# Expert weights cast straight to fp32r in the opening, biases in two fp32r terms, later pooled sums and a swap sent in pieces

**Profiler page.** One profiled execution on the slowest core, in us unless ns is written; L12 is line 12 of the kernel. 1 busy time (PEld: TensorE's weight loads), 2 busy tenths in 40 slices (PEclk: granted clock), 3 DMA queues, 4 the chain that ended last, 5 costly groups with the idle time before them and its releaser, 6 DMA issues.

```text
span 189.2 us, 4746 instructions
## 1 busy us (share of the span) xinstructions
PE 164.3 (87%) x1912; PEld 110.5 (58%) x1912; DVE 137.1 (72%) x250; ACT 99.8 (53%) x171; POOL 77.6 (41%) x73
## 2 busy tenths in 40 slices
PE   7799599697749988799699989899999999999940
PEld 4353134345537777668587867686657657667720
DVE  2325987996987984899678968455758857967970
ACT  2012125657828785569588897754463582662000
POOL 7602604434686634638968833333031230330200
PEclk9999969999975999999999999999999999999995
DMA  1999940074140034000100000000000000000010
GB/s 22 322 363 378 337 92 0 12 198 131 65 103 0 5 82 129 0 3 3 41 3 0 5 3 3 2 3 0 0 20 13 11 19 8 20 19 11 13 24 17
DMA packets 16564, 11.73 MB, mean 62 GB/s; under 512 B 10235, under 2 KB 16539, under 8 KB 16542
## 3 DMA queue, kind: packets, MB, share of 16 engines
q1 hardware_dynamic: 14846, 11.06, 20.0%
q10 hardware_dynamic: 1696, 0.37, 0.9%
HBM read 10.22 MB, written 0.82 MB: 58 GB/s over the span
## 4 chain that ended last, share of the span: by engine, by line
PE 58%; DVE 16%; ACT 8%; issue 6%; DMA 6%; SPq 2%; POOL 1%; DVEq 0%; ACTq 0%; POOLq 0%
PE bank L1019 14%; PE bank L866 5%; PE bank L916 5%; PE bank L893 5%; PE bank L905 4%; PE bank L879 4%; DVE hT L622 4%; PE bank L842 3%; DMA x_sb<-in_x_dram 3%; ACT GXall L454 3%; PE bank L930 3%; DVE ysel L771 3%; PE bank L805 2%; PE bank L813 2%; DVE x_sb L768 2%
## 5 line engine op out<-in xcount | busy, mean ns | idle before, releaser
L363 POOL TENSOR_TENSOR Ex<-Ex,rrec 128x752 f32<-128x752 f32 x16 | 23.2, 1450 | 29.0 <-DVE rrec L669 28.8
L409 POOL TENSOR_TENSOR h_fine<-x_sb,h_coarse 128x752 fp32r<-128x752 f32 x8 | 14.4, 1802 | 42.2 <-DVE gate L760 23.9
L768 DVE TENSOR_TENSOR x_sb<-bank,gate 128x512 f32<-128x512 f32 x24 | 16.5, 689 | 11.0 <-PE bank L1020 10.9
L1019 PE MATMUL bank<-wd_coarse,h_coarse 128*128 128x512 f32 x48 | 22.7, 473 | 0.0
L667 DVE TENSOR_REDUCE rsum<-Ex 128x16 f32<-128x752 f32 x16 | 14.9, 933 | 6.7 <-ACT Ex L459 6.5
L454 ACT COPY GXall<-bank 128x504 f32<-128x504 f32 x32 | 17.0, 588 | 4.7 <-PE bank L866 4.7
L1019 PE MATMUL bank<-wd_coarse,h_fine 128*128 128x512 f32 x48 | 19.0, 395 | 0.0
L1019 PE MATMUL bank<-wd_fine,h_coarse 128*128 128x512 f32 x48 | 18.9, 394 | 0.0
L879 PE MATMUL bank<-GXall,XQ 64*64 64x188 f32 x256 | 14.1, 335 | 5.2 <-DVE Ex L659 3.7
L459 ACT ACTIVATE Ex<-Ex 128x752 f32<-128x752 f32 x16 | 13.4, 835 | 8.6 <-DVE Ex L659 8.6
L893 PE MATMUL bank<-ident,Ex 111*128 111x111 f32 x128 | 16.3, 272 | 1.8 <-ACT C L471 1.8
(11 more groups left out here) (107 smaller groups left out, 311.3 us busy)
## 6 DMA issues: line engine op xcount, KB each, us to landing
x_sb<-in_x_dram SPq DMA_DIRECT2D x8, 750.0 KB, 11.7
wb<-wrows SPq DMA_DIRECT2D x16, 188.0 KB, 3.6
out_dram<-osb SPq DMA_DIRECT2D x46, 11.8 KB
wd_sb<-in_L_ffn_Wd_dram SPq DMA_DIRECT2D x2, 256.0 KB
XQ<-XQ SPq DMA_DIRECT2D x4, 94.0 KB, 2.7
k_sb<-in_L_attn_K_dram ACTq DMA_DIRECT2D x2, 64.0 KB, 4.9
VOg<-in_L_attn_VO_dram ACTq DMA_DIRECT2D x4, 32.0 KB, 6.6
w_sb<-in_L_ffn_W_dram SPq DMA_DIRECT2D x2, 64.0 KB
```

Source lines behind the costliest of these rows:

```text
L363: pool.tensor_tensor(v, v, rrec[k % 2][:, :].unsqueeze(2).to_broadcast([P, 16, NW]), ALU.mult).then_inc(s_pn, 1)
L768: link(dve, nc.vector.tensor_tensor(z[:, j % 2, :, :], psY[j].rearrange("p (c e) -> p c e", e=E), gate[:, 2 * j + b2, :].unsqueeze(1).to_b ...
L1019: mm(psY[j], h[t % 2][:, c, t0:t0 + P], w[:, c, :], start=(c == 0 and i == 0), stop=False)
```

**Timings so far.**

| What | Before |
|---|---|
| median of the three timed executions | 195.16 us (188.14 to 195.25) |
| profiled execution, its own time | 190.98 us |
| its span | 189.2 us, mean clock of TensorE 0.96 |
| TensorE (PE) busy | 164.3 us, 87% |
| VectorE (DVE) busy | 137.1 us, 72% |
| ScalarE (ACT) busy | 99.8 us, 53% |
| GpSimd (POOL) busy | 77.6 us, 41% |
| TensorE clock granted, 44 to 58 us and 58 to 70 us | 0.88 and 0.86 |
| TensorE's waits for VectorE's score subtraction (L659), 28 to 130 us | 3.7 us in three, the longest 2.5 us |
| ScalarE's idle time before its copies of G (L454) at 33.25 and 39.72 us | 1.39 and 1.40 us |
| one cast of half the expert weights on ScalarE (L539) | 1.16 us |

**Task.**

```python
# 1. pooling: windows of 8 time points (375 padded to 376 -> 47 windows)
xp = x.reshape(B, F, nw, 8).transpose(0, 2, 3, 1)
weights = softmax(einsum('bwkf,of->bwko', xp, w) + b, axis=2)
h = sum(xp * weights, axis=2)                          # (64, 47, 64)
# 2. attention, 8 heads of rank 32, on the layer norm of h
q = einsum('btd,hrd->bhtr', n, Q);  k = einsum('bud,hrd->bhur', n, K)
attn = softmax(einsum('bhtr,bhur->bhtu', q, k) / sqrt(64))
h = h + einsum('bhtd,hde->bte', einsum('bhtu,bud->bhtd', attn, n), VO)
# 3. one of 8 experts for each token, on the layer norm of h
H = gelu(n2 @ W1 + b1)                                 # 256 wide, exact gelu
probs = softmax(H @ Wg + bg);  e = argmax(probs)
h = h + probs[e] * (H @ Wd[e] + bd[e])
```

**Patch.** The bit mask that cut the expert weights to their high bits on VectorE (L678) is gone. ScalarE casts the weights to fp32r directly, in its list between the copies of the opening, and GpSimd subtracts that cast from the weights. The biases are held in two fp32r terms, made on VectorE in steps 10 and 11, where they had been three bf16 terms made on GpSimd in steps 9 to 13. In VectorE's list the sums of rounds 8 to 11 now stand behind the score subtractions of steps 3 and 4 (the products keep their places), and the centring copy of the second quarter moves to ScalarE. The swaps of the third and fourth quarters are sent first for the rows of their first step, then for the rest, each by two transfers.

```diff
-        ROUNDS = {2: [8], 3: [9, 10], 4: [11], 5: [12], 6: [13], 7: [14], 8: [15]}
+        PRODUCTS = {1: [8], 2: [9, 10], 3: [11], 4: [12], 5: [13], 6: [14], 7: [15]}
+        SUMS = {3: [8, 9], 4: [10, 11], 5: [12], 6: [13], 7: [14], 8: [15]}
...
-        BIAS_AT = {9: 0, 10: 1, 11: 2, 12: 3, 13: 4}
+        BIAS_AT = {10: 0, 11: 1}
         WEIGHTS_AT = 10
-        COARSE_AT = {3: 0, 4: 1}
...
             def swap(q):
                 sp.wait_ge(s_xn, q + 1)
-                for half in range(2):
-                    sp.dma_start(XQ[half * F:half * F + F, q, :, 1, 0:NW],
-                                 XQ[(1 - half) * F:(2 - half) * F, q, :, 0, 0:NW]).then_inc(s_swap[q], 16)
+
+                for lo, hi, landed in ((0, 2, s_swap[q]), (2, QP, s_swaprest[q])):
+                    for half in range(2):
+                        sp.dma_start(XQ[half * F:half * F + F, q, lo:hi, 1, 0:NW],
+                                     XQ[(1 - half) * F:(2 - half) * F, q, lo:hi, 0, 0:NW]).then_inc(landed, 16)
...
             def fine_weights():
-                pool.wait_ge(s_wbits, 1)
+                pool.wait_ge(s_wcoarse, HCH)
                 for c in range(HCH):
-                    pool.tensor_tensor(wd_fine_by_e[:, c], wd_sb[:, c], wd_cut[:, c], ALU.subtract).then_inc(s_wfine, 1)
+                    pool.tensor_tensor(wd_fine_by_e[:, c], wd_sb[:, c], wd_coarse_by_e[:, c], ALU.subtract).then_inc(s_wfine, 1)
...
+            def centred(n):
+                act.wait_ge(s_mean, n + 1)
+                act.wait_ge(s_xn, n)
+                nc.scalar.copy(cen[:, :], psLN(n)).then_inc(s_cen, 1)
+
+            def coarse_weights(c):
+                act.wait_ge(s_fload, FLOADS)
+                nc.scalar.copy(wd_coarse_by_e[:, c], wd_sb[:, c]).then_inc(s_wcoarse, 1)
...
             swapped(0)
+            coarse_weights(0)
             evac_g(0)
             copy_weights(6)
             copy_weights(7)
             evac_g(1)
             exp(0)
+            coarse_weights(1)
             evac_g(2)
+            centred(1)
             spread(1)
...
+            def split_bias(i):
+
+                if i == 0:
+                    dve.wait_ge(s_bdload, 32)
+                    nc.vector.tensor_copy(bd2_by_e[:, :, :], bdrow_by_e).then_inc(s_bd, 1)
+                else:
+                    dve.wait_ge(s_bd, 1)
+                    nc.vector.tensor_tensor(bd2_by_e[32:64], bdrow_by_e[32:64], bd2_by_e[32:64], ALU.subtract).then_inc(s_bd, 1)
...
-            def coarse_bits():
-                dve.wait_ge(s_fload, FLOADS)
-                nc.vector.tensor_scalar(wd_bits[:, :], wd_sb[:, :, :, :].rearrange("p c e f -> p (c e f)").bitcast(I32),
-                                        COARSE, None, ALU.bitwise_and).then_inc(s_wbits, 1)
...
             row_sum(0)
-            centred(1)
             max_sub(1)
             scale(1)
             row_sum(1)
             max_sub(2)
-            coarse_bits()
-            window_sum(8)
             for i in range(3, NSTEP + 1):
                 if i in MEAN_AT:
                     centred(MEAN_AT[i])
                 if live(i - 1):
                     row_sum(i - 1)
-                for n in ROUNDS.get(i, []):
-                    window_sum(n)
+                if i >= 5:
+                    for n in SUMS.get(i, []):
+                        window_sum(n)
                 if live(i):
                     max_sub(i)
+                if i < 5:
+
+                    for n in SUMS[i]:
+                        window_sum(n)
+                if i in BIAS_AT:
+                    split_bias(BIAS_AT[i])
...
                 if k % QS == 0:
                     pe.wait_ge(s_xn, q + 1)
                     pe.wait_ge(s_swap[q], 32)
+                elif k % QS == 1 and q in s_swaprest:
+                    pe.wait_ge(s_swaprest[q], 32)
...
-                mm(psY[j], ones3[:, :], bd3[:, :], start=False, stop=True).then_inc(s_y, 1)
+                mm(psY[j], ones2[:, :], bd2[:, :], start=False, stop=True).then_inc(s_y, 1)
```

More of the change, by code:

```diff
@@ L111, in audio_tower_kernel @@
         wd_sb = sb("wd_sb", [P, HCH, E, F])
-        wd_bits = sb("wd_bits", [P, HCH * EC], I32)
         wd_coarse = sb("wd_coarse", [P, HCH, EC], F32R)
         wd_fine = sb("wd_fine", [P, HCH, EC], F32R)
[L115 to L118, removed]
+        bdrow = sb("bdrow", [64, EC])
+        bd2 = sb("bd2", [64, EC], F32R)
+        ones2 = sb("ones2", [64, P], F32R)
         rank = sb("rank", [P, E])
@@ L136, in audio_tower_kernel @@
         z = x_flat[:, 0:2 * EC].rearrange("p (s f e) -> p s f e", s=2, e=E)
-        bias_rest = x_flat[0:96, 2 * EC:3 * EC].rearrange("p (e c) -> p e c", e=E)
         Hs = [x_flat[:, (3 + 3 * s) * EC:(3 + 3 * s) * EC + 2 * HCH * FT].rearrange("p (b c t) -> p b c t", b=2, c=HCH)
               for s in range(2)]
-        bias_mid = bdmid[:, :].rearrange("p (e c) -> p e c", e=E)
         bdrow_by_e = bdrow[:, :].rearrange("p (e c) -> p e c", e=E)
-        bd3_by_e = bd3[:, :].rearrange("p (c e) -> p e c", e=E)
+        bd2_by_e = bd2[:, :].rearrange("p (c e) -> p e c", e=E)
         wd_coarse_by_e = wd_coarse[:, :, :].rearrange("p h (c e) -> p h e c", e=E)
         wd_fine_by_e = wd_fine[:, :, :].rearrange("p h (c e) -> p h e c", e=E)
-        wd_cut = wd_bits[:, :].bitcast(F32).rearrange("p (h e c) -> p h e c", h=HCH, e=E)
         bank = ctx.enter_context(nc.psum_tensor("bank", [P, 8, 512], F32))
@@ L192, in audio_tower_kernel @@
         s_swap = [sem(f"s_swap{q}") for q in range(NQ)]
+        s_swaprest = {q: sem(f"s_swaprest{q}") for q in (2, 3)}
         s_g, s_gev, s_s, s_max, s_sub, s_exp, s_sum, s_rec, s_pn = [
@@ L195, in audio_tower_kernel @@
         s_t, s_pt, s_c, s_cev, s_o, s_res = [sem(n) for n in ("s_t", "s_pt", "s_c", "s_cev", "s_o", "s_res")]
-        s_wbits, s_wcoarse, s_wfine, s_bd = [sem(n) for n in ("s_wbits", "s_wcoarse", "s_wfine", "s_bd")]
+        s_wcoarse, s_wfine, s_bd = [sem(n) for n in ("s_wcoarse", "s_wfine", "s_bd")]
         s_h, s_gelu, s_hc, s_hf, s_lg, s_y = [sem(n) for n in ("s_h", "s_gelu", "s_hc", "s_hf", "s_lg", "s_y")]
@@ L277, in _ @@
             sp.wait_ge(s_vset, 5)
-            for j in range(3):
+            for j in range(2):
                 sp.dma_start(bdrow[32 * j:32 * j + 1, :], bd.rearrange("(o e) c -> o (e c)", o=1)).then_inc(s_bdload, 16)
@@ L359, in normalise @@
                 pool.wait_ge(s_rec, k + 1)
-                if k in (12, 13):
-                    pool.wait_ge(s_bd, k - 8)
                 v = Ex[k % 4][:, :, :, :, 0:NW].rearrange("p h g c u -> p (h g c) u")
@@ L395, in _ @@
                     normalise(i - 1)
-                for n in ROUNDS.get(i + 1, []):
+                for n in PRODUCTS.get(i, []):
                     product(n)
-                if i in BIAS_AT:
-                    split_bias(BIAS_AT[i])
                 if i == WEIGHTS_AT:
@@ L535, in _ @@
                     inverse_root(VAR_AT[i])
[L536 to L539, removed]
             act.wait_ge(s_fload, FLOADS)
@@ L581, in _ @@
             nc.vector.memset(mean64[:, :], 0.0).then_inc(s_vset, 1)
-            nc.vector.memset(ones3[:, :], 1.0).then_inc(s_vset, 1)
+            nc.vector.tensor_scalar(ones2[:, :], warm[0:64, 0:P], 1.0, None, ALU.add).then_inc(s_vset, 1)
             dve.wait_ge(s_vset, 9)
@@ L1058, in _ @@
             pe.wait_ge(s_wfine, HCH)
-            pe.wait_ge(s_bd, 5)
+            pe.wait_ge(s_bd, 2)
             for q in range(NQ):
```

**Effect.** New time over old: 1.049, so slower.

The changed kernel took 198.51 us (median of five executions, 197.53 to 199.89), against 195.16 us before (median of five, 188.14 to 195.45). The ratio to the kernel before is 1.049, 95% interval 1.036 to 1.062. The executions of a kernel fall in a fast and a slow group, and every ratio is taken over the fast group alone, so that here it is larger than the ratio of the medians (1.017). Measured again later, beside its variants, it took 198.36 us against 192.29 us, ratio 1.034 (1.025 to 1.042). The change made the kernel slower.

What follows compares the result with a forecast made beforehand. VectorE was taken to set the pace to about 58 us, TensorE from about 82 us. About 1 us gained, perhaps 1.5 us more if the clock no longer falls before 60 us: from 195.16 to 192.7 us, range 186.5 to 195.8 us.

Steps and rivals of the forecast that it cites:

- two bias terms instead of three bring nothing: Expert stage: the bias product already takes 392 ns in bf16, like the fp32r products beside it, so no gain.
- the later pooled sums let attention step 3 start 3.6 us sooner on VectorE: Opening: mask of 2.13 us gone, two sums of 1.79 us moved behind the subtraction; step 3's subtraction about 3.6 us sooner.
- about 1.6 us of it reaches the third quarter's layer norm: Third quarter: delayed sums hold up GpSimd's product 10 and twelve sums are still needed, so its layer norm gains about 1.6 us.
- the ScalarE casts of the expert weights fit into idle times: Opening: casts of 1.16 us each fit ScalarE idle times of 1.39 and 1.40 us, costing about nothing.
- four sends of a swap instead of two put 1.3 us ahead of the rows for product 14: Behind the third quarter's layer norm: sends of 0.63 us each delay that transfer, leaving 0.3 of 1.6 us.
- the way to the other side: Doubled sends delay product 14 beyond the gain, TensorE idles longer near 78 us, its clock falls: 197.5 us; slower by over 2% 0.08.
- a smaller first piece of the swap is worth 0.7 us in the fourth quarter: Fourth quarter: TensorE stood 1.55 us for the swap; a first piece of a quarter of the size lands sooner, worth 0.7 us.
- The forecast range: Whole kernel: 186.5 to 195.8 us around 192.7 us; within 2% 0.58, faster by over 2% 0.34.

**Why the prediction was wrong.**

The forecast was 192.7 us with no more than a small gain; the kernel took 198.5 us, 4.9% above the one before by the ratio. The main cause is the bias product of the expert stage: the change put it on 64 partitions in place of 96, and that costs 4.8 to 5.1 us. With the bias tiles widened to 96 partitions and nothing else altered, the ratio to the kernel before was 0.999 and, measured again, 1.009.

- **The forecast: two bias terms instead of three bring nothing.** This step failed. I compared the product's 392 ns with its neighbours' 395 ns and left it there. The two terms sit on 64 partitions where three had sat on 96. On 64 rows the product took 493 ns, and it lies between products on 128 rows: the step ahead of it grew from 0.23 to 0.32 us, the two behind it are 0.42 and 0.34 us, and a whole block of seven products took 2.00 us in place of 1.62. The expert stage grew from 54.4 to 60.5 us, with 1.3 us returned at the end: 4.8 us net. That is less than 24 blocks at 0.38 us. Behind five of the 24 bias products stands another product on 64 rows, and from there to the next bias product it took 2.65 to 2.67 us in both kernels: nothing was added. Behind four more stands a product on 128 rows with fewer columns, and these blocks grew by 0.2 us each. With the same fp32r terms on 96 partitions, the added ones zero, the stage took 54.3 us again, and in executions taken in turn the kernel took 193.24 us instead of 198.36 us. In the kernel before, the bf16 product cut to 64 partitions lengthened the stage to 58.2 us. So of the 6.1 us, 3.8 us come with the row count alone and 2.3 us with fp32r on that row count. The trace of the kernel before had the warning: the step from its bias product to the product on 64 rows was 0.32 us, and the first step behind that product 0.34 us (135.30 to 135.64 us), where steps between full products are 0.23 us. The Trainium skill, TensorEngine Tiling (Array Packing), Key Properties, says "Mode switching requires drain: Changing tiling mode (not just tile) drains the TensorE". The traces agree: the longer steps stand on either side of a 64-row product that has 128-row neighbours, and with 96 rows they are 0.23 us.

- **The forecast: the later pooled sums let attention step 3 start 3.6 us sooner on VectorE, and about 1.6 us of it reaches the third quarter's layer norm.** The first half held: counted from the first layer norm, VectorE's maximum of step 3's scores came 3.55 us sooner. The second failed. GpSimd's product 10 waits for the sum of round 8, which now stood behind the subtraction, and the normalising of step 2 stands behind product 10 in GpSimd's list. In the changed kernel TensorE then waited 2.2 us for it and 1.0 us for the sum of round 11 (1.7 us in the kernel with 96 rows), and its clock was 0.50 from 61 to 64 us. The kernel before had one wait of 2.5 us there and a clock of 0.50 from 58 to 61 us. From the first layer norm to the third it took 36.4 us in the changed kernel and 36.3 us before: nothing was left. With 96 rows and the late sums it took 37.0 us. With 96 rows and the sums put back first it took 62.46 - 28.75 = 33.7 us, the clock stayed at full speed from 58 to 70 us, and the ratio fell from 0.999 to 0.986. Up to the expert stage the late sums cost about 2.0 us (97.4 against 95.4 us), as some of the 3.3 us gained was lost again before the fourth layer norm (22.6 us from the third, against 21.5 us with the late sums).

- **The forecast: the ScalarE casts of the expert weights fit into idle times.** They did: 1.17 and 1.14 us, and from the first to the second layer norm the changed kernel took 14.5 us, before 14.4 us.

- **The forecast: four sends of a swap instead of two put 1.3 us ahead of the rows for product 14; and, as the way to the other side, at 197.5 us, TensorE idles longer behind that product and its clock falls.** Both came about in the changed kernel, beside the main cause. The sends ahead of those rows took 2.64 us, before 1.36 us. Product 14 began 8.2 us after the third layer norm, before 7.6 us: only 0.65 us later, as the layer norm's write and the transfer of the rows were 0.3 us shorter each. TensorE stood 2.94 us for the subtraction that follows (2.68 us in the second profile), before 0.98 us, and its clock was 0.50 from 82.85 to 84.85 us and 0.69 for 2 us more, before 1.00. From the third to the fourth layer norm it took 22.3 us, before 20.9 us: 1.5 us lost. In the kernel with 96 rows, which had the same sends, TensorE stood 2.78 us, its clock stayed at 1.00 and the stretch took 21.5 us. No run put the two sends back alone, so this price is read from the traces and not shown by a run. That the 197.5 us lie near the measured 198.5 us is luck, as most of the loss came from the bias product.

- **The forecast: a smaller first piece of the swap is worth 0.7 us in the fourth quarter.** Mis-sized. TensorE's wait of 1.55 us before its transposes fell to 0.48 and 0.63 us in two profiles of the kernel with 96 rows. But it fell to 0.68 us with the swap in one piece, when only the bias part of the change was made. From the layer norm's write to the transposes it took 5.6 us before, 4.7 us with the bias part alone, and 4.5 and 4.65 us with 96 rows and the swap in pieces. So the pieces are worth 0.1 to 0.2 us there; the rest comes with the bias splits taken off GpSimd. TensorE's timeline, first with the bias part alone, then with 96 rows:

```profile
90.33 0.41 PE L840 MATMUL bank<-ident,XQ 128*128 128x128 f32 x2 [0.68 <-issue]
```

```profile
91.67 0.41 PE L848 MATMUL bank<-ident,XQ 128*128 128x128 f32 x2 [0.48 <-issue]
```

- **The clock in the opening.** 2.7 us of the profile's 8.2 us were lost before the first layer norm (32.5 against 29.8 us). There the clock granted from 28 to 32 us was 0.57, before 1.00, and from 0 to 20 us 0.91, before 1.00. This is not a part of the change that I can name: the kernel before with only its bias product cut has the untouched opening, had 0.91 from 0 to 20 us as well, and took 31.4 us to the same mark, and five other profiles lie between 28.7 and 29.8 us. The two profiles of the changed kernel both lie at 32.5 and more. The kernel with 96 rows was profiled in two of its fastest executions (190.13 and 189.91 us, medians 194.02 and 193.24 us), so its profiles show less of such loss than its executions had. Whether the change makes that draw likelier stays open. The forecast range counted on a clock that varies by execution.

The sum for the profiles: bias product 6.1 - 1.3 = 4.8 us, opening 2.7 us, between the first layer norm and the expert stage 0.7 us, together 8.2 us. The 0.7 us are 0.1 us up to the third layer norm, 1.5 us from there to the fourth, and 0.9 us gained behind it. That gain I had not counted: the kernel before with the bias part alone has it too, since GpSimd no longer splits the biases. It took 95.8 us between the marks, before 97.1 us. That is why the bias part alone cost 3 us rather than 5 to 7.

**What to carry to other kernels.**

Read the row count of a product beside its type: a product that uses 64 rows in a chain of 128-row products costs more than its own duration says (0.28 us a block in bf16, 0.38 us in fp32r), and padding with zeros to 96 partitions took that back. Judge a step in a chain by the pitch of the whole block, from start to start, not by the duration of one instruction. When an operation is moved later in one engine's list, follow what frees a buffer for it on the next engine: here VectorE's 3.6 us were paid back by GpSimd's list. Before a transfer is cut in pieces, look at what its queue sends next: the extra sends delay that too.

**What the runs showed that I had not expected.**

The bias product of 512 columns took 396 ns in fp32r on 96 partitions and 493 ns on 64, while the bf16 one took 392 and 387 ns. The Trainium skill, TensorE: Matmul & The Clock Gate, Why this matters for your kernels, says of a single product of small contraction that it takes the same time as a full one. The bf16 rows agree (387 ns on 64 rows). The 493 ns in fp32r do not speak against it: the product on 128 rows right behind took 0.50 us as well. Both begin in the trace at the same time as the load of their weights (0.18 and 0.19 us), while on 96 rows the load began 0.23 us ahead of the product. The load of the 64-row product took 183 ns in fp32r and 93 ns in bf16, and the 90 ns between them are close to the 0.10 us that fp32r adds to a block. That the load at a change of the row count is no longer hidden fits these rows; no run shows it by itself.

VectorE was slower beside GpSimd. In the kernel before, VectorE's write of the fourth quarter's layer norm took 1.90 us while GpSimd cast the biases (timeline of both engines, 86 to 90 us):

```profile
86.58 2.52 POOL L381 CAST bd<-bdrow 96x512 bf16<-96x512 f32 x1
```

```profile
86.95 1.90 DVE L650 TENSOR_TENSOR XQ<-cen,rstd 128x376 f32<-128x376 f32 x1
```

With the cast gone the same write took 0.54 us in the kernel with the bias part alone (timeline of VectorE):

```profile
85.62 0.54 DVE L631 TENSOR_TENSOR XQ<-cen,rstd 128x376 f32<-128x376 f32 x1
```

It stands ahead of the swap that TensorE waits for. The write is 1.36 us shorter, and from its start to TensorE's transposes it took 4.7 us in place of 5.6 us, so about 0.9 us of it reached the chain. Whether the cast was slowed as well no run shows.
